# Wide attention: scores of rows 0 to 7 in two pairs of banks by turns, one tile further ahead of the transposes

## What was changed

The order of the steps for row tiles 0 to 7, and the PSUM columns where their scores lie. Even rows among them use banks 0 and 1, odd rows banks 2 and 3; rows from 8 on use banks 0 to 3 as they did. Scores of row i (1 < i < 8) wait for the exp of row i - 2. In the list, softmax of i + 1 and scores of i + 2 stand ahead of the transposes of i. No instruction is added, left out or resized.

```diff
+    def row(self, i):
+        return CH * 2 * (i % 2) if i < NT // 2 else 0
...
-        out = [("scores", 0), ("softmax", 0)]
+        out = [("scores", 0), ("softmax", 0), ("scores", 1)]
...
-            if i + 1 < NT:
+            if NT // 2 <= i + 1 < NT:
                 out.append(("scores", i + 1))
+            if i + 1 < NT // 2:
+                out.append(("softmax", i + 1))
+                if i + 2 < NT // 2:
+                    out.append(("scores", i + 2))
             for step in turning[:2]:
                 out += [step, ("pause", 0)]
-            if i + 1 < NT:
+            if NT // 2 <= i + 1 < NT:
                 out.append(("softmax", i + 1))
...
                 i, w = n, (n + 1) * P
-                if i:
+                at = self.row(i)
+                if i >= NT // 2:
                     e.wait_ge(*self.exped[i - 1])
+                elif i > 1:
+                    e.wait_ge(*self.exped[i - 2])
                 for k0 in range(0, w, CH):
                     m = min(CH, w - k0)
-                    e.matmul(c.ps[:, k0:k0 + m], self.QT[:, i * P:(i + 1) * P], c.XNT[:, k0:k0 + m], start=True,
+                    e.matmul(c.ps[:, at + k0:at + k0 + m], self.QT[:, i * P:(i + 1) * P], c.XNT[:, k0:k0 + m], start=True,
                              stop=k0 + m < w)
...
-                e.tensor_reduce(nm[:, i:i + 1], c.ps[:, 0:(i + 1) * P], AX, ALU.max).then_inc(self.topped.sem, 1)
+                e.tensor_reduce(nm[:, i:i + 1], c.ps[:, self.row(i):self.row(i) + (i + 1) * P], AX, ALU.max).then_inc(self.topped.sem, 1)
...
-                e.activation(self.prow[i % 2][:, 0:w], c.ps[:, 0:w], ACT.Exp, bias=nm[:, i:i + 1], scale=scale,
+                e.activation(self.prow[i % 2][:, 0:w], c.ps[:, self.row(i):self.row(i) + w], ACT.Exp, bias=nm[:, i:i + 1], scale=scale,
```

More of the change, by code:

```diff
@@ L758, in tensor @@
                 i, w = n, (n + 1) * P
-                if i:
+                at = self.row(i)
+                if i >= NT // 2:
                     e.wait_ge(*self.exped[i - 1])
+                elif i > 1:
+                    e.wait_ge(*self.exped[i - 2])
                 for k0 in range(0, w, CH):
                     m = min(CH, w - k0)
-                    e.matmul(c.ps[:, k0:k0 + m], self.QT[:, i * P:(i + 1) * P], c.XNT[:, k0:k0 + m], start=True,
+                    e.matmul(c.ps[:, at + k0:at + k0 + m], self.QT[:, i * P:(i + 1) * P], c.XNT[:, k0:k0 + m], start=True,
                              stop=k0 + m < w)
-                e.matmul(c.ps[:, i * P:(i + 1) * P], c.IDB[:, :], c.MQB[:, :], start=False,
+                e.matmul(c.ps[:, at + i * P:at + (i + 1) * P], c.IDB[:, :], c.MQB[:, :], start=False,
                          stop=True).then_inc(self.scored.sem, 1)
```

## What the kernel has to compute

```python
scores = jnp.einsum('bsd,de,bte->bst', input_data, qk, input_data) / SCALE
causal = jnp.tril(jnp.ones((S, S), dtype=bool))
scores = jnp.where(causal, scores, -jnp.inf)
attn = jax.nn.softmax(scores, axis=-1)
return jnp.einsum('bst,btd,de->bse', attn, input_data, ov)
```

## The kernel as it stood

| | |
|---|---|
| time, median of 3 runs | 3872.43 us (3870.66 to 3880.73) |
| the profiled execution | 3873.87 us, span 3872.1 us |
| wide attention, row tiles 0 to 8 (scores, exp, transposes) | about 46 to 90 us of the span |
| wide attention, last X written | 231.7 us |
| mean granted TensorE clock, whole span | 0.926 of full |

### Profiler output for the unedited kernel

One profiled execution on the slowest core, in us unless ns is written; L12 is line 12 of the kernel. 1 busy time (PEld: TensorE's weight loads), 2 busy tenths in 40 slices (PEclk: granted clock), 3 DMA queues, 4 the chain that ended last, 5 costly groups with the idle time before them and its releaser, 6 DMA issues.

```text
span 3872.1 us, 72517 instructions
## 1 busy us (share of the span) xinstructions
PE 3519.6 (91%) x29391; PEld 1438.6 (37%) x29391; DVE 3015.4 (78%) x6543; ACT 2320.7 (60%) x2736; POOL 155.9 (4%) x417
## 2 busy tenths in 40 slices
PE   5989889889999997899999979689997999999988
PEld 3756666622222223322222246322224122222254
DVE  5255535589999984699999946788984999999557
ACT  2222232228888885288888862247785388888832
POOL 0000000020000000100000000200001000000000
PEclk8889989969999998699999989779998699999989
DMA  0010430040000000400000000300002200000000
GB/s 29 1 53 1 88 76 1 12 115 21 2 2 2 2 2 11 120 2 2 2 2 2 2 23 1 99 23 2 2 2 55 67 2 2 2 2 2 2 22 11
DMA packets 33140, 84.46 MB, mean 22 GB/s; under 512 B 10370, under 2 KB 25542, under 8 KB 26406
## 3 DMA queue, kind: packets, MB, share of 16 engines
q1 hardware_dynamic: 32662, 78.16, 7.5%
q10 hardware_dynamic: 144, 1.66, 0.1%
HBM read 65.06 MB, written 14.73 MB: 21 GB/s over the span
## 4 chain that ended last, share of the span: by engine, by line
DVE 50%; PE 41%; ACT 3%; issue 2%; SPq 2%; DMA 1%; POOL 1%; ACTq 0%; DVEq 0%
DVE pm L2051 43%; PE ps L1985 6%; PE ps L1943 5%; PE ps L964 4%; PE ps L967 3%; PE ps L1043 3%; PE ps L2260 3%; PE ps L2281 2%; PE ps L1966 2%; SPq L1360 1%; ACT arena L2009 1%; PE ps L1227 1%; PE ps L763 1%; DVE XN L298 1%; PE ps L1982 1%
## 5 line engine op out<-in xcount | busy, mean ns | idle before, releaser
L2051 DVE TENSOR_REDUCE pm<-ps 128x1 f32<-128x512 f32 x3456 | 2109.4, 683 | 95.1 <-PE ps L1943 89.6
L2009 ACT ACTIVATE arena<-ps 128x1024 f32<-128x1024 f32 (+1 forms) x1856 | 1855.9, 1002 | 437.7 <-PE ps L1966 309.6
L1943 PE MATMUL ps<-arena 64*128 64x512 bf16 (+1 forms) x3712 | 1304.1, 399 | 56.8 <-DMA arena<-parts_dram 43.8
L1985 PE MATMUL ps<-arena,VA 128*16 128x256 f32 (+1 forms) x13824 | 1079.7, 384 | 29.1 <-ACT EV L2030 24.1
L1966 PE MATMUL ps<-arena 64*128 64x512 bf16 (+1 forms) x3520 | 1017.3, 379 | 8.5 <-DMA arena<-m_dram 7.8
L1943 PEld LDWEIGHTS ps<-arena 64*128 64x128 bf16 x3712 | 329.1, 93 | 1112.7 <-DVE pm L2051 861.7
L1985 PEld LDWEIGHTS ps<-arena,VA 128*16 128x16 f32 x13824 | 228.0, 94 | 506.4 <-ACT arena L2009 400.8
L1966 PEld LDWEIGHTS ps<-arena 64*128 64x128 bf16 x3520 | 186.6, 94 | 63.3 <-issue 49.3
L983 ACT ACTIVATE EV<-ps 128x512 f32<-128x512 f32 x128 | 76.3, 598 | 203.6 <-PE ps L964 203.6
L995 DVE TENSOR_TENSOR arena<-EV,ps 128x512 f32<-128x512 f32 x128 | 87.9, 687 | 125.4 <-PE ps L967 120.8
L964 PE MATMUL ps<-XNT,arena 128*128 128x512 f32 x304 | 161.8, 615 | 2.3 <-DVE arena L1279 1.5
(11 more groups left out here) (276 smaller groups left out, 2806.1 us busy)
## 6 DMA issues: line engine op xcount, KB each, us to landing
arena<-parts_dram SPq DMA_DIRECT2D x192, 128.0 KB, 2.9
parts_dram<-parts SPq DMA_DIRECT2D x32, 384.0 KB, 2.9
arena<-k_dram SPq DMA_DIRECT2D x20, 528.0 KB, 11.0
arena<-in_pad SPq DMA_DIRECT2D x16, 512.0 KB, 7.9
parts<-k_dram SPq DMA_DIRECT2D x8, 528.0 KB, 6.4
arena<-in_w SPq DMA_DIRECT2D x4, 1024.0 KB, 5.9
VA<-k_dram SPq DMA_DIRECT2D x4, 528.0 KB, 7.1
arena<-in_w12T SPq DMA_DIRECT2D x1, 2048.0 KB, 13.2
```

What stands on the lines that cost most here:

```text
L1943: ins = e.matmul(bank[:, 0:w], QR[half(par), q, 2 * g + pp, qt * P:(qt + 1) * P], KT[half(par), kc, 2 * g + pp, 0:w], start=True, stop=True)
L1985: ins = e.matmul(c.bank(4)[32 * hh:32 * hh + VW, a:b], c.VA[:, j, GH * g + hh, :], self.PB[:, (first + hh) % self.PBS, a:b], start=j == 0 ...
L2009: e.activation(self.PB[:, s:s + 2, offs[0]:CH], c.bank(t % 4, 2).rearrange("p (a t) -> p a t", a=2)[:, :, offs[0]:CH], ACT.Exp, scale=self ...
L2051: e.tensor_reduce(top, bank, AX, ALU.max).then_inc(self.emptied_v.sem, 1)
```

## Timing with the edit

Change in run time: -0.24%.

| | before | changed |
|---|---|---|
| time, median of 7 runs each | 3875.76 us (3870.66 to 3880.73) | 3866.48 us (3860.14 to 3869.86) |
| ratio | | 0.9976, 95% interval 0.9967 to 0.9986 |
| the profiled execution's span | 3872.1 us | 3866.4 us |
| first maximum to row 8's maximum (starts) | 46.61 to 90.11: 43.50 us | 45.26 to 79.39: 34.13 us |
| first maximum to row 9's maximum | 52.34 us | 44.52 us |

The kernel became faster by 9.3 us, 0.24%; the interval is 0.14 to 0.33%. The stretch that the change touches lost 9.37 us, and the stage as a whole 8.00 us. Lines of the changed file from the scores on are numbered 11 higher than before (the maximum, line 806, is line 817).

The account below looks back on a forecast made before the run. The prediction took a ring through TensorE, VectorE and ScalarE to bound the stretch from 46 to 90 us, with VectorE bounding it afterwards. It took 7.5 us from 3872.4, giving 3865 us, between 3857 and 3873.

Parts of the forecast that it names:

- a ring through three engines bounds the short rows: From 46 to 90 us no engine is full; scores, transposes, copy, maximum and exp follow in series, 7.8 us a row.
- VectorE's idle time is what can be won: VectorE idles 15.5 of 44 us, 9.7 behind transposes; 7 to 8 of those 9.7 were expected to go.
- the scores must leave the ring: Scores of row i + 1 lie ready in the other banks, so VectorE takes the next maximum on reaching it.
- VectorE at 5 to 6 us in a wide row: After the change VectorE should bound these rows, at 5 to 6 us for wide ones against 6 to 7.8.
- the narrow rows, whose idle time was to stay in part: Of VectorE's 15.5 us idle from 46 to 90 us, some stays: the start-up and the first rows; no size given.
- Little of it to come back, since row 8 starts from the same state.: From row 8 on, little of the gain is lost again, as later stages follow in series; no size given.
- The sum: Whole kernel: 3872.4 - 7.5 = 3865 us.
- The clock as the danger: Scores ahead of transposes delay copies; the clock falls in later long TensorE-bound rows, costing more than the gain: about 3876 us.

## Afterwards

### Why the prediction held in time, and where its steps were off

The main cause of the gain: before, VectorE stood idle in the short rows (row tiles 0 to 8, from the first maximum to row 8's), because it went on to the next maximum only behind a copy that waited for exp, scores and transposes in series. The change lets it work through; it does the same 28 us of work (28.57 and 28.05) in 34.13 us in place of 43.50. Doing each of its chain steps (the small dependent operations of line 512, part of the convolution's kernels) twice in the changed kernel shows that it is the bound afterwards: 15.80 us more VectorE work made the stretch 15.99 us longer.

- **That a ring through three engines bounds the short rows, and that VectorE's idle time is what can be won.** Right. VectorE's idle time before its copies of the transposes fell from 9.7 to 2.5 us; 7 to 8 were forecast to go, 7.2 went. With the waits for scores and the small gaps its time without work fell by 8.85 us in all.
- **That the scores must leave the ring, and that the second pair of banks does this.** Too narrow: this step of the reasoning fell. With the order alone changed, and every row's scores still in the same banks and waiting for the exp of the row before, the stretch took 34.52 us; with the banks alone changed, in the old order, 36.02. From the first maximum to row 9's the three stand at 44.52 (both), 45.02 (order) and 44.85 (banks), against 52.34 before. Either half alone shortens the ring to less than the work that VectorE has in a row, and past that a second cut wins next to nothing. The two halves are substitutes, not parts of a sum.
- **VectorE at 5 to 6 us in a wide row, against 6 to 7.8 before.** The steps from row 4's maximum to row 8's took 5.31, 4.58, 5.43 and 8.07 us, against 5.19, 7.58, 6.60 and 7.29 before. The last one was mis-sized: 18 chain steps stand between those two maxima, 12 before. The four together are only 3.27 us shorter. Of the 9.37 us that the short rows lost, the other 6.10 came ahead of row 4's maximum, in part because VectorE's work moved behind it (9.83 us stood there before, 8.30 after). By idle time 4.57 us went there and 4.29 in the wide rows, so the narrow rows, whose idle time was to stay in part, gave half.
- **"Little of it to come back, since row 8 starts from the same state."** Mis-sized: 1.55 us of 9.37 came back at once. Row 9's scores, the same six matmuls, took 2.42 us before, at full clock, where TensorE had been idle for 2.83 us. In the changed kernel they took 3.98 us, at a granted clock of 0.58, where it had waited 3.60 us for the exp of row 8. With the order alone changed, and the same wait of 3.60 us, they took 4.09; with the banks alone changed, after 2.83 us, 2.42.
- **The sum.** 7.5 us were forecast; the stage gained 8.00 us, and the median of the whole 9.3 (0.14 to 0.33% by the interval, 5 to 13 us, which 8.00 fits). In the profiled pair another 1.35 us lie ahead of the first maximum, and the lead then falls from 9.35 us at the last write of X to 5.7 at the end. Neither place is touched by the change: in all six profiles the first maximum comes between 45.26 and 46.76 us. That 3865 us lies so near the measured 3866.48 is partly luck. The start of the sum, 3872.4 us, was the median of three runs and lies 3.3 us under that of seven, while the gain was 1.8 us more than forecast. Within the 7.5 us, too little idle time was given up (7 to 8 against 8.85 us) and too little was taken to come back (1.55 us); the two partly cancel.
- **The clock as the danger.** It was named for the rows from 8 on, and cost 1.55 us in one of them; from row 9's maximum to row 15's the stretches are alike (110.42 and 110.22 us, clock 0.85 both). A share of the gain may be the clock's, as it stood at 0.84 before and 0.95 after in the short rows; TensorE's work there fell by 2.98 us, and taking all of this for the clock's bounds that share (an estimate from busy times). By the same estimate it is at most 2.05 of 7.48 us with the banks alone changed, and 1.45 of 8.98 with the order alone.

### What to carry to other kernels

When three engines pass a row around in a ring, compare the ring's length with the busiest engine's work in a row: the gain ends where the ring is shorter than that work, and the first cut that gets there takes nearly all of it (here either of two). So try the reorder that costs no buffers before giving each row its own banks, and look next at what the newly bound engine does: here more than half of VectorE's work in the stretch, 57 chain steps at 0.275 us, belongs to another job. Ask also where such work stands. With each chain step done twice in the kernel before, the steps between a copy and the next maximum lengthened the ring (5.60 us in six rows), though VectorE stood idle elsewhere in it. Measure such a change on its own stretch of the trace, not on a whole time that spreads wider than the gain.

### What the hardware showed that was not expected

- The granted clock does not follow from the length of the last wait alone. Row 9's six score matmuls took 2.42 us at full clock (1.00, 2.4 GHz) behind waits of 2.83 us (the kernel before, and the banks alone changed) and of 3.66 us (the kernel before with doubled chain steps). They took 3.98 and 4.09 us, at clocks of 0.58 and 0.57, behind 3.60 us (the changed kernel, and the order alone changed), and 4.63 us at 0.50 (1.2 GHz) behind 6.79 us (the changed kernel with doubled chain steps). The Trainium skill (TensorE: Matmul & The Clock Gate, What's actually happening) says that the throttled state is the default and activity releases it. The dearer matmuls behind 3.60 and 6.79 us agree with that; the 3.66 us that left the time at 2.42 shows that one wait does not tell it.
- The same 130 matmuls differed by half in price. They took 23.88 us in the changed kernel (clock 0.95, TensorE without work for 10.25 us of the stretch), 26.86 us before (0.84, 16.64 us) and 35.52 us before with doubled chain steps (0.70, 21.45 us). Idle time alone does not order them: with the order alone changed they took 25.41 us with only 9.11 us without work.
- What dear matmuls cost depends on whether another engine waits for them. In the kernel before with doubled chain steps the parts of a row in which VectorE waits for TensorE grew by 6.77 us; in the changed kernel with doubled steps 7.13 us more of matmul time did not show.
